# A decoder layer on one core: the low-part pass of the feed-forward up projection over 128 rows instead of 64

## The edit

The second pass takes all 128 rows of `gm_split`. The low part of B is held in both halves of the rows: GpSimd writes the lower half as before, and ScalarE copies it to the upper half, behind the copies of the last attention output and ahead of the first copies of the down projection. TensorE waits for that copy instead of GpSimd's subtraction. The product of the two low parts, which was left out before, is now computed.

```diff
-        b_twice, b_low = xnT_hi[:, 1, 0:E], xnT_lo[0:ER, 0, 0:E]
+        b_twice, b_low_twice = xnT_hi[:, 1, 0:E], xnT_lo[:, 0, 0:E]
...
             def ffn_up(*tiles):
                 for n in tiles:
-                    pe.wait_ge(b_split, 1)
+                    pe.wait_ge(b_twinned, 1)
                     pe.wait_ge(f_gT_lo, n // 2 + 1)
...
                     pe.matmul(FFN_Y[n][:, :], gm_split[:, cols], b_twice, start=True, stop=False)
-                    pe.matmul(FFN_Y[n][:, :], gm_split[0:ER, cols], b_low, start=False, stop=True).then_inc(f_y, 1)
+                    pe.matmul(FFN_Y[n][:, :], gm_split[:, cols], b_low_twice, start=False, stop=True).then_inc(f_y, 1)
...
             output_hi(LAST, 0)
             output_hi(LAST, 1)
+            act.wait_ge(b_split, 1)
+            copy(b_low_twice[ER:P, :], b_low_twice[0:ER, :].bitcast(F32)).then_inc(b_twinned, 1)
             ffn_copy_xT(0, 1, 2, 3, 4, 5)
...
             pool.wait_ge(b_hi_done, 1)
-            lo_part(b_low, bT[:, :], b_twice[0:ER, :]).then_inc(b_split, 1)
+            lo_part(b_low_twice[0:ER, :], bT[:, :], b_twice[0:ER, :]).then_inc(b_split, 1)
```

More of the change, by code:

```diff
@@ L244, in decoder_layer @@
         small_turned, small_copied = sem("small_turned"), sem("small_copied")
-        b_hi_done, b_split = sem("b_hi_done"), sem("b_split")
+        b_hi_done, b_split, b_twinned = sem("b_hi_done"), sem("b_split"), sem("b_twinned")
         wv0_hi_done, wv0_split = sem("wv0_hi_done"), sem("wv0_split")
```

## The program it belongs to

```python
# x: (16, 64, 512), 1024 tokens
x = x + linear(layernorm(x), block_sparse_weight) + bias
x = x + cross_attention(layernorm(x), ctx)        # 32 heads, 8 KV heads, rope
x = x + ffn(layernorm(x), A, B, Wr)

def ffn(x, A, B, Wr):                              # 4 experts of rank 16
    logits = flat @ Wr.T
    topk_vals, topk_idx = top_k(logits, 2)
    gates = softmax(sparse)                        # all but the two best: -inf
    mid = einsum('tf,erf->ter', flat, A)
    all_deltas = einsum('ter,eor->teo', mid, B) * 4
    return sum(gates[:, :, None] * all_deltas, axis=1)
```

## Baseline

| what | value |
|---|---|
| median of 3 runs | 638.71 us (636.85 to 640.61) |
| profiled execution, span | 637.9 us |
| TensorE busy | 617.0 us (97%) |
| VectorE busy | 512.1 us (80%) |
| ScalarE busy | 268.0 us (42%) |
| GpSimd busy | 138.9 us (22%) |
| ScalarE, copies from a bank to 64x512 float32 (L763) | 594 ns each |

### One profiled run, no edit

How to read it: one execution, slowest core, us unless ns; L and a number is a source line. 1 busy time by engine, 2 the same in 40 slices (tenths; PEclk the granted TensorE clock), 3 DMA queues, 4 the chain that set the end, 5 groups by cost and what they waited for, 6 DMA issues and landing times.

```text
span 637.9 us, 9691 instructions
## 1 busy us (share of the span) xinstructions
PE 617.0 (97%) x3362; PEld 521.3 (82%) x3362; DVE 512.1 (80%) x860; ACT 268.0 (42%) x462; POOL 138.9 (22%) x109
## 2 busy tenths in 40 slices
PE   5989999999999999999999999999999999999897
PEld 5978798987788888888888888888888888888683
DVE  5788777667988798879778887977888797979875
ACT  4443333353545262544435262633535272454311
POOL 0253505113330203033012303210330303031020
PEclk9999999999999999999999999999999999999797
DMA  9871424327500610430061034006101510400003
GB/s 300 281 193 43 149 68 131 93 106 119 195 1 5 162 66 0 100 130 0 0 164 66 0 59 141 30 0 164 66 0 29 135 66 1 99 0 1 1 2 132
DMA packets 48955, 52.57 MB, mean 82 GB/s; under 512 B 6244, under 2 KB 35172, under 8 KB 48936
## 3 DMA queue, kind: packets, MB, share of 16 engines
q1 hardware_dynamic: 48936, 52.32, 28.7%
HBM read 41.83 MB, written 10.49 MB: 82 GB/s over the span
## 4 chain that ended last, share of the span: by engine, by line
PE 86%; DVE 5%; issue 4%; POOL 2%; DMA 2%; ACT 1%; SPq 0%; DVEq 0%; POOLq 0%; ACTq 0%
PE bank L431 22%; PE bank L433 21%; PE bank L432 21%; PE bank L609 8%; PE bank L437 4%; PE bank L632 3%; PE bank L635 2%; PE bank L704 1%; DVE late L979 1%; POOL wide_lo L1393 1%; DMA raw<-in_L_xattn_Wo 1%; DVE raw L1014 1%; POOL rstd L1398 1%; DMA raw<-in_ctx 1%; PE bank L728 1%
## 5 line engine op out<-in xcount | busy, mean ns | idle before, releaser
L1393 POOL TENSOR_TENSOR wide_lo<-raw,wide_hi 128x512 fp32r<-128x512 f32 x64 | 91.8, 1465 | 346.6 <-ACT wide_hi L763 346.6
L431 PE MATMUL bank<-wide_hi,mid_hi 128*128 128x512 f32 x320 | 125.8, 393 | 1.6 <-DVE rope_tmp L979 1.6
L763 ACT ACTIVATE rope_tmp<-bank 64x512 f32<-64x512 f32 x160 | 95.0, 594 | 74.2 <-PE bank L433 46.3
L432 PE MATMUL bank<-wide_lo,mid_hi 128*128 128x512 f32 x320 | 124.9, 390 | 0.0
L433 PE MATMUL bank<-wide_hi,mid_lo 128*128 128x512 f32 x320 | 124.8, 390 | 0.0
L431 PE MATMUL bank<-xnT_hi,wide_hi 128*128 128x512 f32 x256 | 105.9, 414 | 0.3 <-POOL wide_lo L1393 0.3
L433 PE MATMUL bank<-xnT_hi,wide_lo 128*128 128x512 f32 x256 | 100.3, 392 | 0.0
L432 PE MATMUL bank<-xnT_lo,wide_hi 128*128 128x512 f32 x256 | 99.9, 390 | 0.0
L979 DVE TENSOR_TENSOR xacc<-xacc,bank 128x512 f32<-128x512 f32 (+1 forms) x72 | 47.2, 681 | 32.5 <-PE bank L433 32.5
L431 PEld LDWEIGHTS bank<-wide_hi,mid_hi 128*128 128x128 f32 x320 | 60.4, 189 | 14.5 <-DVE rope_tmp L979 2.2
L433 PEld LDWEIGHTS bank<-wide_hi,mid_lo 128*128 128x128 f32 x320 | 60.3, 188 | 12.7
(11 more groups left out here) (120 smaller groups left out, 921.5 us busy)
## 6 DMA issues: line engine op xcount, KB each, us to landing
v_scratch<-soft SPq DMA_DIRECT2D x32, 256.0 KB, 2.7
raw<-in_L_xattn_Wq SPq DMA_DIRECT2D x8, 1024.0 KB, 8.0
late<-v_scratch SPq DMA_DIRECT2D x32, 256.0 KB, 5.2
raw<-in_L_xattn_Wo SPq DMA_DIRECT2D x8, 1024.0 KB, 5.4
late<-v_scratch SPq DMA_DIRECT2D x8, 512.0 KB, 6.5
raw<-in_ctx SPq DMA_DIRECT2D x8, 256.0 KB, 4.6
q_mem<-in_L_xattn_Wv SPq DMA_DIRECT2D x4, 512.0 KB, 5.8
q_mem<-in_L_xattn_Wk SPq DMA_DIRECT2D x4, 512.0 KB, 6.3
```

Of the source, the lines that this page charges most:

```text
L431: pe.matmul(dst, lhs[0], rhs[0], start=first, stop=False)
L432: pe.matmul(dst, lhs[0], rhs[1], start=False, stop=False)
L763: return act.activation(dst, src, ACT.Copy)
L1393: return pool.tensor_tensor(dst_lo, value, hi.bitcast(F32), ALU.subtract)
```

## Forecast, written ahead of the run

The prediction took TensorE's passes to set the pace in the up projection and VectorE its end; 1.1 + 0.55 = about 1.7 us off 638.7 gave 637.0 us, range 635.2 to 639.0.

## Measured

About level: a run takes 0.27% less time than it did.

The changed kernel takes 636.73 us (median of 22 runs, 634.38 to 639.16), the kernel before 638.87 us beside it (22 runs). The runs of each kernel lie in two groups (of the changed kernel 634.4 to 635.9 and 637.6 to 639.2 us), so that a median can jump from one group to the other. The medians differ by 2.1 us; the ratio taken over all these runs is 0.9973, with a 95% interval of 0.9961 to 0.9985: 1.7 us less, between 1.0 and 2.5 us. The time lies in the range forecast. The profiled execution of the changed kernel has a span of 636.3 us.

What follows compares the result with a forecast made beforehand.

Steps and rivals of the forecast that it cites:

- The first term: First half of the up projection: eight passes at 0.23 instead of 0.43 us save 1.6 us, 1.1 us reaching the chain.
- The second term: End of the up projection: TensorE's 0.55 us of idle time before VectorE's last result goes.
- even if the clock fell: Last up passes: a tile every 0.46 us, sooner than VectorE's 0.67 us, even if the clock falls late; 0.55 us goes.
- The added copy: ScalarE's new copy, about 0.6 us, falls where ScalarE is idle for several us and its input is ready; costs nothing.
- the ends of the stores: End of the kernel: the ends of the store aren't shortened; no size given.

## Afterwards

### Why the prediction was right

**The main cause.** In the up projection a 128-row pass and a 64-row pass alternated, and each change of height kept the next weight load (183 and 186 ns, the medians of the two) from running while the pass before it streamed: passes came 0.43 us apart instead of 0.23, at the full granted clock of 1.00 (the 2.4 GHz level). With all passes at 128 rows the stretch from the first up pass to the last result fell from 10.81 to 9.16 us, and the kernel from 638.87 to 636.73 us (ratio 0.9973, 0.9961 to 0.9985). That it is the change of height and not the height is shown by the kernel before with its 64-row passes only put behind one another: it had a stretch of 9.18 us and a ratio of 0.9978 (0.9959 to 0.9996), with 0.24 us between 64-row passes and 0.42 us at the change. Nor is it that two passes in turn add into one bank: in the changed kernel they still do, 0.23 us apart.

The Trainium skill says, on its page "TensorEngine Tiling (Array Packing)", section "Key Properties", that a change of the tiling mode drains TensorE. The traces are in keeping with it: each change of height cost about 0.20 us at the higher clock. A bullet on the Trainium skill's page "TensorE: Matmul & The Clock Gate", "The mechanism" in its Part 3, says that a weight load overlaps running matmuls only where their row groups differ; the opening of the same section also allows it for loads into a background weight buffer. The measurement differs from the bullet: passes over the same rows, 64 or 128 high, came 0.23 to 0.24 us apart with loads of 184 to 188 ns among them, and these loads can't all have waited. Which buffer they went to, no trace here shows.

**The first term: eight passes save 1.6 us, of which 1.1 reach the chain.** It held in the part that counts. The first eight passes fell from 3.46 to 2.06 us, 1.4 us and not quite 1.6, and the transposes behind them then waited 0.34 us for VectorE's gated rows, the limit that the prediction had named. From the first up pass to the first of VectorE's last seven results it was 5.47 us before (624.62 to 630.09) and 4.46 us after (624.47 to 628.93): 1.01 us.

**The second term: the 0.55 us goes in which VectorE waited for TensorE's last pass.** It held. The last seven results took 5.34 us before (630.09 to 635.43) and 4.70 us after: 0.64 us. 1.01 and 0.64 make the 1.65 us of the stretch. That they add up to just the 1.65 us forecast is in part luck: one term came out 0.1 us smaller, the other 0.1 us larger.

**The terms don't belong to one half each.** With 128 rows in the first four tiles alone the stretch was 9.36 us, 1.45 us less than before; with 128 rows in the last four alone, 10.17 us, 0.64 us less. Together these would be 2.09 us, but both make 1.65. With the first half alone, the last eight passes took 4.35 us instead of 4.81, since fewer of them fell into the lower clock, and most of VectorE's idle time went with it. In that one execution the first half alone brought nearly all of the gain. What changed when the clock falls was not tried apart.

**The clock doesn't matter for the end, once heights don't alternate.** The prediction said that the wait would go even if the clock fell, but for a reason that holds at the higher clock alone: a tile every 0.46 us, sooner than VectorE takes it. At the lower clock two passes take 0.86 us, longer than VectorE's 0.67 us. What helps is VectorE's lag: it starts the second half with three tiles of the first still to finish. With 128 rows in the last four tiles alone the granted clock was 0.50 (1.2 GHz) during those passes, in the one execution profiled; they took 0.43 us each, and VectorE still ran its seven results without a gap in 4.70 us.

**The added copy: no cost seen, but not for the reason given.** The prediction put the copy into a stretch in which ScalarE is idle for several us. There was little idle time in that place: before, ScalarE went on to the two copies behind it with no idle time and then 0.26 us (first two lines); its long idle time, 6.13 us, came only after them. With the added copy of 0.63 us (last two lines, the changed kernel) these two ended 0.36 us later, counted from the start of the copies ahead of them (600.46 us before, 600.56 after):

```profile
601.50 0.60 ACT L763 ACTIVATE k_rot<-bank 128x512 f32<-128x512 f32 x1
602.36 0.60 ACT L763 ACTIVATE k_rot<-bank 128x512 f32<-128x512 f32 x1 [0.26 <-PE bank L437]
...
601.67 0.63 ACT L763 ACTIVATE xnT_lo<-xnT_lo 64x512 fp32r<-64x512 f32 x1
602.33 1.09 ACT L763 ACTIVATE k_rot<-bank 128x512 f32<-128x512 f32 x2
```

TensorE's next transposes into the banks thus emptied began at 608.28 us, 4.9 us after the copies were done, and without idle time, so the delay was taken up there. With the copy and its wait but 64-row passes the stretch was 10.83 us against 10.81, and the ratio 1.0014 (0.9995 to 1.0033), which neither shows a cost nor excludes one of up to 2.1 us ahead of the up projection.

**A term that the sum left out.** The prediction said only that the ends of the stores aren't shortened. By the profiles they got longer, and of the 1.65 us about 0.2 us was given back: from the last result to the end it was 2.5 us before (635.43 to 637.9) and 2.7 us after (633.63 to 636.3). A store of 256 KB at the 384 GB/s seen there takes 0.68 us, and results now come every 0.67 us, so the stores queue without a gap. This is the busy time of the changed kernel by stretch, with the share of the DMA engines and GB/s as its last two columns:

```profile
630.90:632.00 1.10, 0.00 (x0) 0.00 (x0) 1.10 (x3) 0.00 (x0) 0.00 (x0) 1.00 1.04 384
632.00:633.60 1.60, 0.00 (x0) 0.00 (x0) 1.60 (x3) 0.00 (x0) 0.00 (x0) 1.00 1.04 383
```

The other executions fit: 2.6 us where the results also ran in one block of 4.70 us (only the last four tiles at 128 rows, or the passes grouped by height), 2.4 to 2.5 us where VectorE had idle time among them. That the queue of stores is what lengthened the end was read from these rows and not tried by itself. The interval of the measured gain, 1.0 to 2.5 us, is too wide to tell 1.45 from 1.65 us.

### What to carry to other kernels

Where TensorE's passes start further apart than their columns explain, at a full granted clock, compare the heights of neighbouring passes and look whether weight loads and passes take turns. Keep neighbours at one height, by filling the rows with something harmless or by putting passes of one height together, which here had the same effect within the intervals and needed no extra copy. Then find the next limit before summing up: here VectorE's gated rows and its results left 1.65 us of the some 4 us that TensorE's passes gained (3.46 to 2.06 us for the first eight, 4.81 to 2.08 us for the last).

### What the runs showed of the hardware that was not expected

A change of height costs more at the lower clock: 512 columns took 0.43 us at a granted clock of 0.50 with one height and 0.72 us with alternating heights, 0.29 us for the change against 0.20 us at 1.00. The passes of the kernel before at the lower clock, and its busy time by stretch with the clock behind POOL:

```profile
632.40 0.79 PE L728 MATMUL bank<-xnT_lo,xnT_hi 64*128 64x512 f32 x1
633.12 0.79 PE L727 MATMUL bank<-xnT_hi 128*128 128x512 f32 x1
...
631.20:634.70 3.50, 3.44 (x5) 1.20 (x5) 2.95 (x6) 0.00 (x0) 0.00 (x0) 0.50 0.88 324
```

And the clock itself fell at different moments in kernels that differ only in the up projection: near 631 us before, near 630 us with the first half changed, already at about 628.4 us, in an idle time of 1.18 us, with only the second half changed, and not at all while the up projection ran with passes grouped by height, nor with all passes at 128 rows, for which this is the stretch of the last eight:

```profile
628.60:630.90 2.30, 2.08 (x8) 1.43 (x8) 2.27 (x4) 0.00 (x0) 0.00 (x0) 1.00 0.45 167
```

Why it fell at these moments stays open.
